# Expert passes with unrolled tiles, and the second weights read by the PE through a register address

## What was changed

The loops over groups are gone on the PE, DVE, ACT, GpSimd and SyncE: each group is written out, and the counts of semaphores become constants. The buffers `w2_of_tile`, the semaphore `w2` and DVE's copy are gone. The PE reads the plan once per group, unpacks the experts, and gives each `result` matmul its moving operand directly in `m.w2`, at an address from a register. The PE's first `hidden` and second `transposed` of a pass move into group 0, behind the wait for the plan.

```diff
-    def over_groups(eng, group):
-        group(0)
-        with eng.Fori(1, LASTQ) as q:
+    def over_groups(group):
+        for q in range(NGROUP):
             group(q)
-        group(LASTQ)
...
-        group(0)
-        with sp.Fori(1, LASTQ - 1) as q:
+        for q in range(LASTQ):
             group(q)
-        group(LASTQ - 1)
...
-        def result(t, j):
-            wait(pe, s.w2, t + 1)
+        def result(t, j, owner):
             wait(pe, s.h_act, t + 1)
             wait(pe, s.h_dve, t + 1)
             wait(pe, s.y_raw, t - 1)
             for f in range(FB):
-                mm = pe.matmul(y_ps[j % 2][:, 0:D], h[j % 2][:, f, :], w2[j][:, D * f:D * f + D],
+                mm = pe.matmul(y_ps[j % 2][:, 0:D], h[j % 2][:, f, :], m.w2[:, bass.ds(owner + D * f, D)],
                                start=(f == 0), stop=(f == FB - 1))
             mm.then_inc(s.y_ps, 1)
...
         def group(q):
+            at = [FF * owner for owner in experts_of(pe, q)]
             for j in range(GROUP):
                 if ends(q, j):
                     break
                 t = q * GROUP + j + NTILE * turn
+                if t == NTILE * turn:
+                    hidden(t, 0)
+                    transposed(t + 1, 0, 1)
                 if not ends(q, j + 1):
                     hidden(t + 1, j + 1)
                 if not ends(q, j + 2):
                     transposed(t + 2, q + (j + 2) // GROUP, (j + 2) % GROUP)
-                result(t, j)
+                result(t, j, at[j])
...
         transposed(NTILE * turn, 0, 0)
-        hidden(NTILE * turn, 0)
-        transposed(NTILE * turn + 1, 0, 1)
-        over_groups(pe, group)
+        r.planned(pe, last)
+        over_groups(group)
...
-        def weights(j, owner):
-
-            nc.vector.tensor_copy(w2[j % GROUP][:], m.w2[:, bass.ds(owner * FF, FF)]).then_inc(s.w2, 1)
...
                 result(t, q, j, owner[j])
                 if not ends(q, j + 2):
-                    weights(j + 2, owner[j + 2])
                     hidden(t + 2, j + 2, owner[j + 2])
```

More of the change, by code:

```diff
@@ L1417, in experts @@
         semaphores(ctx, nc, prefix, "x_t_ps x_t w1 h_ps h_act h_dve y_ps y")
-    s.where, s.w2 = semaphores(ctx, nc, prefix, "where w2")
+    (s.where,) = semaphores(ctx, nc, prefix, "where")
     begun = sb("begun", 1)
@@ L1426, in experts @@
     x_t = [sb(f"x_t{j}", P) for j in range(2)]
-    w2 = [sb(f"w2_of_tile{j}", FF) for j in range(GROUP)]
     w1 = [sb(f"w1_of_tile{j}", FF) for j in range(GROUP)]
@@ L1488, in group @@
                                              y[j][:], None).then_inc(stored[j], 16)
-        over_groups(pool, group)
+        over_groups(group)
     def results_there(eng, turn):
@@ L1494, in results_there, with tensor @@
             eng.wait_ge(stored[j], of_slot(j, turn + 1))
-    def tensor(pe, turn):
+    def tensor(pe, turn, last):
         def transposed(t, q, j):
@@ L1585, in vector @@
         for t in range(2):
-            weights(t, owner[t])
             destinations(t + NTILE * turn, t)
             hidden(t + NTILE * turn, t, owner[t])
-        over_groups(dve, group)
+        over_groups(group)
     def scalar(act, turn, last):
@@ L1630, in scalar @@
         hidden(NTILE * turn, 0, owner[0])
-        over_groups(act, group)
+        over_groups(group)
     s.sync, s.gpsimd, s.tensor, s.vector, s.scalar = sync, gpsimd, tensor, vector, scalar
@@ L1944, in _ @@
             at.tensor(pe)
-            ex.tensor(pe, 0)
+            ex.tensor(pe, 0, LAST)
             sp_.tensor(pe)
-            ex.tensor(pe, 1)
+            ex.tensor(pe, 1, LAST2)
         @block.vector
```

## The computation

```python
x = x + attn_a(layernorm(x), ...)
x = x + ffn(layernorm(x), router_w, router_b, W1, b1, W2, b2)
x = x + attn_b(layernorm(x), ...)
x = x + ffn(layernorm(x), router_w, router_b, W1, b1, W2, b2)

def ffn(x, router_w, router_b, W1, b1, W2, b2):        # 8 experts, 128 -> 512 -> 128, top 2
    logits = x @ router_w + router_b
    topk_scores, topk_idx = top_k(logits, 2)
    gates = softmax(topk_scores)
    ...
    h = relu(x @ w1 + bb1)          # one expert
    y = h @ w2 + bb2
    out = out + y * c[..., None]    # c: the gate of this expert, 0 where it was not chosen
```

## Baseline

| what | value |
|---|---|
| median of 3 runs | 515.18 us |
| profiled execution, its own time | 516.13 us |
| its span, first to last instruction | 514.1 us |
| mean granted TensorE clock | 0.828 |
| PE busy | 403.1 us (78%) |
| DVE busy | 374.7 us (73%) |
| ACT busy | 223.2 us (43%) |
| GpSimd busy | 182.1 us (35%) |
| PE `hidden` matmuls (L1508), 624 | 86.5 us |
| PE `result` matmuls (L1518), 624 | 83.3 us |
| DVE copy of second weights (L1556), 78 | 35.8 us, 459 ns each |

### Its profile

How to read it: one execution, slowest core, us unless ns; L and a number is a source line. 1 busy time by engine, 2 the same in 40 slices (tenths; PEclk the granted TensorE clock), 3 DMA queues, 4 the chain that set the end, 5 groups by cost and what they waited for, 6 DMA issues and landing times.

```text
span 514.1 us, 12669 instructions
## 1 busy us (share of the span) xinstructions
PE 403.1 (78%) x3397; PEld 345.3 (67%) x3397; DVE 374.7 (73%) x1565; ACT 223.2 (43%) x624; POOL 182.1 (35%) x235
## 2 busy tenths in 40 slices
PE   0499899999999974199999917888887259999950
PEld 0277687787777863099999914666675149999940
DVE  3447888798888845558898845888876628889844
ACT  1546466375474513057777601111110037777720
POOL 4699301130330305324554520143333504455440
PEclk9979999999999976579999965555655559999985
DMA  7960000000000001212222150000000212222218
GB/s 161 299 158 2 1 1 5 19 23 3 22 17 8 22 1 42 70 52 63 77 67 72 51 152 27 6 28 28 24 23 21 71 43 69 61 72 72 67 39 239
DMA packets 41050, 29.31 MB, mean 57 GB/s; under 512 B 5936, under 2 KB 37456, under 8 KB 41008
## 3 DMA queue, kind: packets, MB, share of 16 engines
q1 hardware_dynamic: 30336, 16.66, 12.9%
q0 software_dynamic: 4544, 9.38, 5.1%
q10 hardware_dynamic: 6128, 2.76, 2.0%
HBM read 16.23 MB, written 12.55 MB: 56 GB/s over the span
## 4 chain that ended last, share of the span: by engine, by line
PE 55%; DVE 22%; issue 9%; ACT 6%; DMA 5%; POOL 1%; DVEq 0%; ACTq 0%; SPq 0%; POOLq 0%
PE banks L1508 14%; PE banks L1518 13%; PE banks L1693 2%; PE banks L1692 2%; PE banks L898 2%; PE banks L1691 2%; PE banks L1500 2%; DMA x_rows<-in_L_attn_a_x_dram 2%; DMA results<-expert_results 2%; PE banks L1708 2%; PE banks L814 1%; PE banks L1694 1%; ACT q_t L1237 1%; PE banks L1709 1%; DVE at_xn L1022 1%
## 5 line engine op out<-in xcount | busy, mean ns | idle before, releaser
L660 POOL DMA_INDIRECT expert_inputs<-ro_rows,ro_slots x64 | 63.5, 993 | 205.0 <-DVE ro_slots L654 190.4
L1487 POOL DMA_INDIRECT expert_results<-ex_y,ex_to x78 | 75.6, 970 | 98.3 <-DVE ex_y L1564 87.9
L1508 PE MATMUL banks<-ex_x_t,ex_w_of_tile 128*128 128x128 f32 x624 | 86.5, 284 | 1.4 <-ACT ex_x_t L1595 1.4
L1518 PE MATMUL banks<-ex_w_of_tile,ex_h 128*128 128x128 f32 x624 | 83.3, 277 | 1.1 <-DVE ex_y_raw L1561 0.7
L1508 PEld LDWEIGHTS banks<-ex_x_t,ex_w_of_tile 128*128 128x128 f32 x624 | 79.2, 199 | 2.8 <-ACT ex_x_t L1595 2.8
L1518 PEld LDWEIGHTS banks<-ex_w_of_tile,ex_h 128*128 128x128 f32 x624 | 76.7, 194 | 1.5 <-issue 1.4
L1599 ACT COPY ex_w_of_tile<-w 128x512 f32 x78 | 48.2, 619 | 15.6 <-DVE plan L709 15.6
L1545 DVE TENSOR_SCALAR ex_h<-banks,b 128x128 f32<-128x128 f32 x156 | 46.7, 340 | 8.2 <-PE banks L1508 8.0
L1607 ACT ACTIVATE ex_h<-banks,b 128x128 f32<-128x128 f32 x156 | 48.3, 360 | 2.3 <-PE banks L1508 2.3
L1595 ACT COPY ex_x_t<-banks 128x128 f32<-128x128 f32 x78 | 20.7, 265 | 53.6 <-PE banks L1500 53.6
L1500 PE MATMUL banks<-const,ex_x_in 128*128 128x128 f32 x78 | 22.2, 285 | 23.5 <-issue 12.0
(11 more groups left out here) (256 smaller groups left out, 879.7 us busy)
## 6 DMA issues: line engine op xcount, KB each, us to landing
ex_x_in<-expert_inputs SPq DMA_DIRECT2D x78, 65.0 KB
w<-in_L_ffn_W_dram SPq DMA_DIRECT2D x1, 2048.0 KB, 9.0
w<-in_L_ffn_W_dram SPq DMA_DIRECT2D x8, 256.0 KB, 7.2
results<-expert_results SPq DMA_DIRECT2D x6, 256.0 KB, 4.2
expert_results<-ex_y,ex_to POOLq DMA_INDIRECT x78
expert_inputs<-zero_rows SPq DMA_DIRECT2D x2, 520.0 KB, 9.6
expert_inputs<-ro_rows,ro_slots POOLq DMA_INDIRECT x64, 2.4
results<-expert_results SPq DMA_DIRECT2D x2, 512.0 KB, 6.3
```

What stands on the lines that cost most here:

```text
L660: self.nc.gpsimd.indirect_dma_start(rows_out[:, :], bass.IndirectOffsetOnAxis(ap=self.slots[n.par][:, 2 * u + k:2 * u + k + 1], axis=0), s ...
L1487: nc.gpsimd.indirect_dma_start(rows_out[:, :], bass.IndirectOffsetOnAxis(ap=to[j][:], axis=0), y[j][:], None).then_inc(stored[j], 16)
L1508: mm = pe.matmul(h_ps[j % 2][f // 2][:, P * (f % 2):P * (f % 2) + P], w1[j % GROUP][:, P * f:P * f + P], x_t[j % 2][:], start=True, stop=True)
L1518: mm = pe.matmul(y_ps[j % 2][:, 0:D], h[j % 2][:, f, :], w2[j][:, D * f:D * f + D], start=(f == 0), stop=(f == FB - 1))
```

## Forecast, written ahead of the run

The prediction took the PE to bound the middle of both passes: 515.2 us, less 1.5 for shorter ends, plus 6.3 for plan reads, addresses at nothing, gave 520.0 us, range 512.5 to 536.0 us.

## Measured

New time over old: 1.0203, so slower.

The changed kernel takes 525.82 us (median of 4 runs, 524.37 to 528.42), the kernel before 515.41 us beside it (514.96 to 516.79): 10.4 us slower, a ratio of 1.0203 with a 95% interval of 1.0158 to 1.0248. The profiled execution of the changed kernel took 528.42 us, its slowest run, and its span is 526.6 us.

A forecast was written before the change was run, and what follows sets the result against it.

The forecast's parts named there:

- The PE bounds the passes, and DVE's copy is off the path: Middle of both expert passes: PE busy 15.00 of 15 us, DVE about 13.2, so removing DVE's copy shortens nothing there.
- The loops' branches cost the PE nothing: Loops over groups on the PE: their branches cost nothing now, as no idle time shows.
- The ends of the passes get 1.5 us shorter: End of each pass, where the chain goes from PE to DVE: 0.6 us saved over two passes, perhaps 1.5 us.
- The read of the plan per group: PE group starts: reading and unpacking the plan costs 0.47 us each, 9.4 us for 20; about two thirds, 6.3 us, charged.
- The addresses cost nothing to a few microseconds: Each result matmul on the PE: working out its address, offset by dropped loop-wait register counts, costs nothing to a few microseconds.
- The sum: Whole kernel: 515.2 - 1.5 + 9.4 gives 523.1; with about two thirds of the group cost, 6.3 us, it gives 520.0.
- The other side: PE's sequencer runs far enough ahead to hide all new work; only the shorter tails remain, about 513.5 us.

## Afterwards

### Why the prediction had the direction right and the mechanism only in part

The main cause: the PE's sequencer got its new work, the address arithmetic and the read of the plan, in the places where it has little slack, behind the wait for `h` and between two groups. The kernel with this work went from 515.41 to 525.82 us. With the unpacking of each tile's expert put ahead of the wait for `h` and the next group's read ahead of the fourth tile's wait, the same work and one instruction more per tile, the kernel took 514.15 us, the time of the kernel before beside it (514.19 us).

- **The PE bounds the passes, and DVE's copy is off the path.** Right. A kernel without the copy and without the PE's new work (every tile takes the weights of experts 0 to 3 at constant addresses) took 513.33 us, and the unrolled kernel with the copy and no read on the PE 514.34 us; 34 tiles in the middle of a pass took 64.46 us in the first, and 64.46 and 64.48 us in the second.
- **The loops' branches cost the PE nothing.** Right. Unrolling alone gave a ratio of 0.9988 (0.9965 to 1.001), and no faster tile.
- **The ends of the passes get 1.5 us shorter.** Too much. From the start of the last `hidden` to the end of DVE's last result the two passes took 4.34 + 4.69 = 9.03 us before and 4.68 + 4.36 = 9.04 us after: nothing came back. Without the PE's new work, leaving out the copy was worth 1.0 us between two medians whose intervals overlap.
- **The read of the plan per group costs 0.47 us on its own, less what the PE hides (20 reads, 9.4 us, of which two thirds were charged, 6.3 us).** This step failed. With the read kept and the addresses constant the kernel took 514.17 us, and 34 tiles took 64.46 us, no more than without the read. The price came from DVE's idle time at its group starts. In the kernel with the read alone the PE's sequencer began the read 1.31 us before the array needed the next `hidden` (252.84 against 254.15 us); in the changed kernel it began 0.72 us before (256.59 against 257.31 us), and the read, two instructions that handle what was read and the next waits took until 257.4 us. So the read added 3.1 to 3.2 us in 34 tiles to what the addresses cost, 6.3 us in both passes, and only because the addresses had used up the lead. That this equals the 6.3 us that the prediction charged is chance: those were two thirds of a price from another engine.
- **The addresses cost nothing to a few microseconds, in exchange for the counts of the loop.** In the sum they stood at nothing; this term was mis-sized. The exchange wasn't even: 128 register instructions for counts went away on the PE and 448 for addresses came. With the reads at the start of the pass and the addresses kept, 34 tiles took 66.78 and 66.46 us in place of 64.46, 4.3 us in both passes. The number of addresses counted only for the lead of the read: with one address per tile in place of four and the read kept, the long pieces at the group starts were nearly gone, but 34 tiles still took 66.63 and 66.39 us. The wait for ACT's half of `h` had come to stand on the first unpacking instruction, and up to three register instructions of 0.1 us each then ran between a ready `h` and the weight load, against a slack of 0.2 us; before, it was one. With the unpacking alone put ahead of that wait the kernel took 520.55 us, and the longer `result` pieces (1.00 in place of 0.89 us) were gone.
- **The sum.** Predicted 520.0, measured 525.82 us. The 5.8 us between them are the 4.3 us of the addresses and the 1.5 us that the ends didn't give. This split takes the addresses first; since the read alone cost nothing, its 6.3 us belong to the two together.
- **The other side, a sequencer that hides everything at about 513.5 us.** It didn't come about in this kernel, but it was a real possibility: with the unpacking and the read moved ahead of waits, 514.15 us were reached by the order of instructions.

The rival that a matmul with an operand from a register is slow by itself is excluded in the middle of the pass by the kernel of 514.15 us: it has all four such matmuls per tile, and 34 tiles took 65.01 and 64.88 us. Its remaining 0.5 us stand at the fourth tile of a group, where the read now is ahead of the wait; no run moved the read further.

The Trainium skill, in "Advanced Engine Details and Errata", section "Sequencer and Instruction Queues", describes the sequencer as pushing engine instructions into a queue, where each waits for its semaphores, while control instructions are executed by the sequencer itself. The traces agree: before, the sequencer was at the waits of the next `hidden` at 250.811 us, past the eight weight loads of a `result` of which the last started at 251.498 us, and in the changed kernel the unpacking instruction that carries the wait for `h` started at 251.955 us, right after `h` was ready at 251.92 us, and the `result`'s first weight load only at 252.248 us, after three register instructions.

The same notes, the Trainium skill, say in "Runtime: NRT & Kernel Launch", section "Instruction fetch mechanics", that taken branches outside a small window stall the fetch of instructions, and that kernels therefore prefer unrolling. No run here shows a gain of that kind: the PE's loop branches, up to 234 ns long, were hidden before, and unrolling alone was worth less than the runs' spread.

### What to carry to other kernels

Before adding register work to the bounding engine, ask how far its sequencer runs ahead of the datapath, and put the work where the sequencer waits anyway: addresses and loads of registers ahead of a late semaphore wait, and between it and the first matmul no more than the slack there allows (0.2 us here, one or two register instructions). Look in the generated program at which instruction the waits landed on; an expression that is only worked out where it is used drags its arithmetic behind the wait. A copy on an engine with idle time is not worth removing at the cost of such work: the best version here that computes the right result took 514.15 us, no less than before (514.19 us).

### What was not expected of the hardware

- Costs of the PE's sequencer don't add. In 34 tiles the read alone cost 0, the addresses alone 2.0 to 2.3 us, both together 5.2 to 5.5 us, against 64.46 us.
- A register instruction is shown with 32 to 46 ns but holds the PE's sequencer for about 0.1 us: the three in a row began at 251.955, 252.056 and 252.153 us. The page counts none of this as busy time, and the PE's matmul busy share even rose, from 78% to 79%.
- In the kernel before, and with constant addresses, the first weight load of a `result` started 0.20 to 0.21 us after ACT's half of `h`; in the changed kernel 0.32 us or more. Yet the delay of 0.11 us shows only in every second tile: the tile behind a delayed one finds its `h` ready earlier by as much.
- Ten reads of the plan in a row at the start of a pass kept the PE from rows that had landed for 1.65 and 2.37 us (0.14 us before the first pass without them).
